# Attention masks added on quarters of TensorE, eps added on GpSimd, and another order of the items

### What is the reference?

```python
xn = layernorm(x)
s = tanh(concat([xn, causal_softmax((xn @ w_dec) @ xn.T) @ xn]) @ w_out.T + b_out)
for l in range(2):                                  # g starts as xn
    q, k, v = split(shift_token(g) @ wqkv[l])       # 8 heads of 64
    q, k = rotary_xpos(l2norm(q) * qs[l], l2norm(k) * ks[l])
    # windows of 64 queries; each sees its own and the window before
    sim = 8 * q @ k.T;  sim[(i < j) | (i > j + 64) | (j == -1)] = -max
    g = g + softmax(sim) @ v @ wo[l]
    h = layernorm(shift_token(g)) * lg[l] + lb[l]   # eps 1e-5 added to the variance
    a, b = split(h @ w1[l] + b1[l])
    g = g + a * gelu(b) @ w2[l] + b2[l]
out = x + s * silu(g)
```

### What was edited?

The mask of a score bank is added by two matmuls, one for each half of the queries; with the two banks these are four matmuls, each with a 64x64 identity and 64 rows of the mask. The mask tile holds the blocks [causal, band, causal, none] in both halves of the partitions. The addition of eps to the variance moves from VectorE to GpSimd. The rotation tables of a layer are made by two items, those of k and those of q, and each rotation waits for its own. A projection waits for the rounded weights before its first matmul and for the rests before the matmul that reads them; for n = 0 the matmul with the rest of the weights comes last. All items get a new order; of that table only the entries around the first projections are shown.

```diff
@@ the order table, the entries that place the first projections @@
-        "x_transpose": [24, 35, 100, 119, 262, 315, 377, 428],
-        "k_project": [42, 67, 132, 207, 268, 322, 392, 445],
-        "q_project": [50, 83, 121, 150, 272, 327, 387, 439],
...
+        "x_transpose": [23, 37, 86, 116, 264, 318, 374, 431],
+        "k_project": [39, 72, 130, 170, 271, 327, 388, 451],
+        "q_project": [48, 94, 122, 148, 274, 331, 384, 441],
...
-        "keep_busy": [..., 27, 28, 29, 36, 37, 38, 40, 44, 45, 47, 48, 49, 52, ...],
+        "keep_busy": [..., 27, 28, 29, 30, 32, 34, 41, 42, 44, 45, 46, 51, ...],
...
-        "token_shift": [26, 39, 105, 123, 265, 317, 379, 433],
+        "token_shift": [26, 59, 89, 121, 267, 320, 376, 433],
-        "exp_table": [199],
+        "exp_table": [305],
-        "in_norm": [20, 32, 94, 106],
-        "hT_rest": [31, 71, 114, 130, 267, 321, 383, 436],
-        "tables": [43, 247],
+        "in_norm": [19, 31, 82, 108],
+        "hT_rest": [35, 77, 103, 131, 269, 324, 380, 435],
+        "tables": [47, 49, 218, 221],
...
-        "split_first": [33, 41, 73],
+        "split_first": [36, 40, 84],
...
@@ -179,7 +179,7 @@
         b2_sb = late_sb[:, columns(LATE, "b2")].rearrange("p (l d) -> p l d", l=LAYERS)
         ident_bf = sb("ident_bf", [P, P], BF16)
         dec_mask = sb("dec_mask", [P, 3 * P], BF16)
-        win_mask = sb("win_mask", [P, TPS, P], BF16)
+        win_mask = sb("win_mask", [P, 2 * P], BF16)
         rope_l = sb("rope_l", [P, LAYERS, 4, TPS, DH])
 
         wqkv_sb = sb("wqkv_sb", [P, LAYERS, 3, INNER])
@@ -425,6 +425,8 @@
 
             def inverse_std(i):
 
+                pool.wait_ge(aggregated, i + 1)
+                pool.tensor_scalar(var_eps[:, i:i + 1], mean_var[:, i, 1:2], EPS, None, ALU.add).then_inc(var_made, 1)
                 pool.wait_ge(var_made, i + 1)
                 pool.tensor_tensor(rstd[:, i:i + 1], var_eps[:, i:i + 1], minus_half[:, 0:1],
                                    ALU.pow).then_inc(rstd_made, 1)
@@ -500,7 +502,7 @@
 
             def win_masks(_):
                 act.wait_ge(late_loaded, 16)
-                act.activation(win_mask[:].rearrange("p t k -> p (t k)"), late_sb[:, columns(LATE, "win_mask")],
+                act.activation(win_mask[:], late_sb[:, columns(LATE, "win_mask")],
                                ACT.Copy).then_inc(win_mask_made, 1)
 
             def round_weights(k):
@@ -670,10 +672,12 @@
             dve.memset(minus_half[:], -0.5).then_inc(filled, 1)
             dve.memset(v_sb[:, :, :, DH:VH], 1.0).then_inc(ones_made, 1)
 
-            def tables(l):
-
+            def tables(m):
+
+
+                l, first = m // 2, (2, 0)[m % 2]
                 dve.wait_ge((rotate_loaded, late_loaded)[l], 16)
-                for i in range(4):
+                for i in (first, first + 1):
                     ins = dve.tensor_tensor(rope_l[:, l, i], rope_sb[:, i],
                                             qk_scale_sb[l][:, i, :].unsqueeze(1).broadcast_to([P, TPS, DH]),
                                             ALU.mult)
@@ -682,8 +686,6 @@
             def variance(i):
                 dve.drain()
                 dve.bn_aggr(mean_var[:, i, :], stats[:, i, :]).then_inc(aggregated, 1)
-                dve.wait_ge(aggregated, i + 1)
-                dve.tensor_scalar(var_eps[:, i:i + 1], mean_var[:, i, 1:2], EPS, None, ALU.add).then_inc(var_made, 1)
 
             def normed(dst, src, i):
                 return dve.tensor_scalar(dst, src, mean_var[:, i, 0:1], rstd[:, i:i + 1], ALU.subtract, ALU.mult)
@@ -748,7 +750,7 @@
 
                 l, s, t, _ = place(n)
                 dve.wait_ge(q_squared, n + 1)
-                dve.wait_ge(tables_made, l + 1)
+                dve.wait_ge(tables_made, 2 * l + 2)
                 if n >= 2:
                     dve.wait_ge(qT_ready, n - 1)
                 dve.tensor_tensor(heads(qa[:, n % 2]), heads(Q), table(l, 0, t), ALU.mult)
@@ -757,7 +759,7 @@
             def k_rope(n):
                 l, s, t, _ = place(n)
                 dve.wait_ge(k_squared, n + 1)
-                dve.wait_ge(tables_made, l + 1)
+                dve.wait_ge(tables_made, 2 * l + 1)
                 if n >= 2:
                     dve.wait_ge(kT_ready, n - 1)
                 dve.tensor_tensor(heads(ka[:, n % 2]), heads(K), table(l, 2, t), ALU.mult)
@@ -923,12 +925,18 @@
 
                 l, s, t, _ = place(n)
                 hi, lo = [h[:, s, t * P:(t + 1) * P] for h in (hT_hi, hT_lo)]
-                pe.wait_ge(w_split[l], WEIGHT_ORDER.index(i) + 1)
+                pe.wait_ge(w_rounded, 3 * l + WEIGHT_ORDER.index(i) + 1)
                 pe.wait_ge(hT_hi_ready, n + 1)
                 pe.matmul(bank, hi, wqkv_hi[:, l, i], start=True, stop=False)
-                pe.matmul(bank, hi, wqkv_lo[:, l, i], start=False, stop=False)
-                pe.wait_ge(hT_lo_ready, n + 1)
-                pe.matmul(bank, lo, wqkv_hi[:, l, i], start=False, stop=True).then_inc(done, 1)
+                if n == 0:
+                    pe.wait_ge(hT_lo_ready, n + 1)
+                    pe.matmul(bank, lo, wqkv_hi[:, l, i], start=False, stop=False)
+                pe.wait_ge(w_split[l], WEIGHT_ORDER.index(i) + 1)
+                last = pe.matmul(bank, hi, wqkv_lo[:, l, i], start=False, stop=n == 0)
+                if n:
+                    pe.wait_ge(hT_lo_ready, n + 1)
+                    last = pe.matmul(bank, lo, wqkv_hi[:, l, i], start=False, stop=True)
+                last.then_inc(done, 1)
 
             def k_project(n):
 
@@ -986,9 +994,14 @@
                         pe.wait_ge(pT_copied, 2 * n - 1 + e)
                     elif e:
                         pe.wait_ge(hT_lo_ready, NT)
-                    pe.matmul(S[e].rearrange("p (j k) -> p j k", j=4), ident_bf[:],
-                              win_mask[:, t, :].unsqueeze(1).broadcast_to([P, 4, P]), start=True,
-                              stop=False, skip_group_check=True)
+
+
+                for e in range(2):
+                    r = slice(e * DH, (e + 1) * DH)
+                    for w, block in ((0, 0 if t else 2), (1, 1)):
+                        pe.matmul(S[e][w * WIN:(w + 1) * WIN].rearrange("p (j k) -> p j k", j=4), ident_bf[r, r],
+                                  win_mask[r, block * WIN:(block + 2) * WIN].unsqueeze(1).broadcast_to([DH, 4, P]),
+                                  start=True, stop=False, skip_group_check=True)
                 for j in range(4):
                     for e in range(2):
                         r = slice(e * DH, (e + 1) * DH)
@@ -1181,12 +1194,10 @@
 
     a, b = np.arange(WIN)[:, None], np.arange(WIN)[None, :]
     causal, band, none = b <= a, b >= a, np.zeros((WIN, WIN), bool)
-    first = np.block([[causal, none], [band, causal]])
-    second = np.block([[causal, band], [band, causal]])
     i, j = np.arange(SEQ)[:, None], np.arange(SEQ)[None, :]
     dec = j < i
     dec[0, 0] = True
-    win = np.where(np.concatenate([first, second], axis=1), 0.0, MASKED)
+    win = np.where(np.tile(np.concatenate([causal, band, causal, none], axis=1), (2, 1)), 0.0, MASKED)
     dec = np.where(np.concatenate([dec[:P, :P], dec[P:, :]], axis=1), 0.0, MASKED)
 
     half_idx = np.arange(0, DH, 2, dtype=np.float32)
```

More of the change, by code:

```diff
@@ L48 @@
 ORDER = {
-        "keep_busy": [1, 2, 3, 4, 5, 6, 7, 8, 9, 11, 12, 13, 15, 17, 18, 19, 22, 23, 25, 27, 28, 29, 36, 37, 38, 40,
-        44, 45, 47, 48, 49, 52, 53, 55, 56, 57, 74, 75, 80, 82, 86, 87, 90, 97, 98, 101, 107, 120, 125, 128],
-        "x_transpose": [24, 35, 100, 119, 262, 315, 377, 428],
-        "k_project": [42, 67, 132, 207, 268, 322, 392, 445],
-        "q_project": [50, 83, 121, 150, 272, 327, 387, 439],
-        "dec_tokens": [61, 143],
-        "dec_query": [63, 141],
-        "v_project": [91, 108, 167, 243, 298, 380, 432, 471],
@@ L57 @@
[L57 to L72, removed]
-        "exp_table": [199],
-        "round_weights": [30, 34, 58, 211, 214, 259],
@@ L95 @@
-        569, 579, 582, 586],
-        "silu_tanh": [521, 564, 588, 593],
-        "in_stats": [10, 14, 76, 79],
-        "in_norm": [20, 32, 94, 106],
-        "hT_rest": [31, 71, 114, 130, 267, 321, 383, 436],
-        "tables": [43, 247],
[L101 to L132, removed]
@@ L133 @@
-        "split_first": [33, 41, 73],
+        "keep_busy": [1, 2, 3, 4, 5, 6, 7, 8, 9, 11, 12, 13, 15, 16, 17, 18, 20, 22, 24, 27, 28, 29, 30, 32, 34, 41,
+        42, 44, 45, 46, 51, 52, 54, 55, 56, 57, 58, 60, 69, 71, 85, 92, 93, 104, 105, 107, 112, 114, 115, 135],
+        "x_transpose": [23, 37, 86, 116, 264, 318, 374, 431],
+        "k_project": [39, 72, 130, 170, 271, 327, 388, 451],
+        "q_project": [48, 94, 122, 148, 274, 331, 384, 441],
+        "dec_tokens": [63, 144],
+        "dec_query": [66, 142],
@@ new lines @@
+        "v_project": [88, 100, 156, 243, 289, 369, 432, 472],
+        "dec_scores": [81, 164],
+        "dec_transpose": [106, 186],
```

(75 more changed lines are left out.)

### What did one profiled run look like?

How to read it: one execution, slowest core, us unless ns; L and a number is a source line. 1 busy time by engine, 2 the same in 40 slices (tenths; PEclk the granted TensorE clock), 3 DMA queues, 4 the chain that set the end, 5 groups by cost and what they waited for, 6 DMA issues and landing times.

```text
span 122.5 us, 3195 instructions; the slowest of 8 cores (120.7 to 122.5 us)
## 1 busy us (share of the span) xinstructions
PE 110.5 (90%) x1118; PEld 87.4 (71%) x1118; DVE 85.6 (70%) x243; ACT 89.0 (73%) x220; POOL 75.6 (62%) x75
## 2 busy tenths in 40 slices
PE   6849699999999989999999999999989899899880
PEld 4536476768698678678876797787668777678660
DVE  1485899999396696679747973897696065854872
ACT  4172819949987898864999799959937969965440
POOL 0300899999996779968966992299899400410300
PEclk9976999999999999999999999999999999999999
DMA  3899984022000000300000001200000040000001
GB/s 63 157 295 313 306 267 142 25 49 46 5 0 0 5 0 0 87 5 0 0 3 8 0 0 30 65 0 0 0 5 0 0 90 3 3 21 5 0 21 43
DMA packets 3743, 6.32 MB, mean 52 GB/s; under 512 B 542, under 2 KB 1694, under 8 KB 3728
## 3 DMA queue, kind: packets, MB, share of 16 engines
q1 hardware_dynamic: 3728, 6.12, 18.5%
HBM read 4.79 MB, written 0.26 MB: 41 GB/s over the span
## 4 chain that ended last, share of the span: by engine, by line
PE 57%; DVE 14%; ACT 11%; issue 11%; DMA 2%; POOL 1%; DVEq 1%; ACTq 0%; POOLq 0%
PE psum L1105 5%; PE psum L1036 5%; PE psum L1053 4%; PE psum L1015 4%; PE psum L1114 3%; PE psum L928 3%; PE psum L989 3%; PE psum L1044 3%; PE psum L1001 3%; ACT prob L571 3%; PE psum L931 3%; PE psum L929 3%; PE psum L1006 2%; DMA x_in<-in_x 2%; ACT L571 2%
## 5 line engine op out<-in xcount | busy, mean ns | idle before, releaser
L429 POOL TENSOR_TENSOR rstd<-var_eps,minus_half 128x1 f32<-128x1 f32 x12 | 6.6, 552 | 21.6 <-DVE var_eps L686 21.5
L571 ACT ACTIVATE prob<-psum,nmax 128x128 f32<-128x128 f32 x64 | 17.8, 384 | 0.1
L468 POOL TENSOR_TENSOR ka<-ka,kb 128x512 f32<-128x512 f32 x8 | 10.2, 1276 | 8.4 <-DVE kb L764 8.4
L449 POOL TENSOR_TENSOR q_rnorm<-q_ssq_c,minus_half 128x8 f32<-128x8 f32 x8 | 13.2, 1650 | 2.6 <-DVE q_ssq_c L745 2.6
L1105 PE MATMUL psum<-hnT,w_sb 128*114 128x128 f32 (+1 forms) x96 | 14.2, 279 | 0.5 <-ACT hnT L595 0.5
L455 POOL TENSOR_TENSOR qa<-qa,qb 128x512 f32<-128x512 f32 x8 | 10.2, 1276 | 5.2 <-DVE qb L755 5.2
L443 POOL TENSOR_TENSOR k_rnorm<-k_ssq_c,minus_half 128x8 f32<-128x8 f32 x8 | 13.2, 1646 | 0.3 <-DVE k_ssq_c L732 0.3
L1105 PEld LDWEIGHTS psum<-hnT,w_sb 128*114 128x114 f32 (+1 forms) x96 | 11.8, 178 | 1.8 <-ACT hnT L595 1.0
L607 ACT ACTIVATE gl<-psum,b_sb 114x128 f32<-114x128 f32 (+1 forms) x24 | 8.3, 366 | 6.3 <-PE psum L1105 6.1
L771 DVE TENSOR_REDUCE nmax<-psum 128x4 f32<-128x512 f32 x16 | 10.7, 682 | 2.4 <-PE psum L1006 2.3
L928 PE MATMUL psum<-wqkv_hi,hT_hi 128*128 128x512 f32 x24 | 11.8, 492 | 0.3 <-ACT hT_hi L523 0.3
(11 more groups left out here) (125 smaller groups left out, 315.5 us busy)
## 6 DMA issues: line engine op xcount, KB each, us to landing
wqkv_sb<-in_wqkv SPq DMA_DIRECT2D x6, 256.0 KB, 9.9
v_mid<-v_sb SPq DMA_DIRECT2D x8, 130.0 KB, 2.5
w_sb<-in_w SPq DMA_DIRECT2D x1, 682.0 KB
wo_sb<-in_wo SPq DMA_DIRECT2D x1, 512.0 KB, 10.6
late_sb<-in_late SPq DMA_DIRECT2D x1, 450.5 KB, 9.8
decode_sb<-in_decode SPq DMA_DIRECT2D x1, 448.0 KB, 7.5
rotate_sb<-in_rotate SPq DMA_DIRECT2D x1, 384.0 KB, 6.1
w_sb<-in_w SPq DMA_DIRECT2D x1, 342.0 KB
```

Of the source, the lines that this page charges most:

```text
L449: pool.tensor_tensor(q_rnorm[:, n % NT, :], q_ssq_c[:, n % 2], minus_half[:], ALU.pow).then_inc(q_rnorm_ready, 1)
L571: ins = act.activation(prob[:, n % 2, e, j * P:(j + 1) * P], S[e][:, j * P:(j + 1) * P], ACT.Exp, bias=nmax[:, n % 2, e, j:j + 1])
```

### How fast was the old version?

| | before |
|---|---|
| median of 3 runs | 124.49 us (124.19 to 124.58) |
| the profiled execution, its own time | 124.5 us |
| span of the slowest core in it | 122.5 us (cores: 120.7 to 122.5) |
| TensorE busy | 110.5 us (90%) |
| ScalarE busy | 89.0 us (73%) |
| VectorE busy | 85.6 us (70%) |
| GpSimd busy | 75.6 us (62%) |
| mask matmuls (line 989) | 16, 4.8 us |
| additions of the rotation parts on GpSimd (lines 455 and 468) | 16, 20.4 us |
| powers of the variances on GpSimd (line 429) | 12, 6.6 us |

### What happened to the run time?

New time over old: 0.9762, so faster.

The changed kernel takes 121.78 us (median of 4 runs, 121.09 to 121.92), the kernel before, beside it, 124.53 us. The ratio is 0.9762 with a 95% interval of 0.9728 to 0.9796: 2.4% faster, about 3.0 us by the ratio. All eight cores are shorter, not only the slowest: cores 0 to 3 took 120.8 to 121.1 us before and 118.5 to 119.9 us after.

A forecast was written before the change was run, and what follows sets the result against it. The prediction took the kernel as bound by TensorE and the handovers around it. Start 0.9 plus masks 1.2 minus eps 0.1, with the order at zero, made 2.0 us saved: 122.5 us, range 121.0 to 124.3.

The forecast's parts named there:

- the masks: Score stages: four mask matmuls on different array quarters take about 0.39 us instead of 0.61; 1.2 us kept of 1.8.
- the start: First projection: needing only the rounded weights, it begins earlier; about 0.9 us of 1.2 reaches the rotation on VectorE.
- part is lost to waits for other engines: Score stages: some wait for ScalarE or VectorE anyway, so 1.2 us of the masks' 1.8 is kept.
- the first projection could begin at the rounded weights: Start: rounded weights were there at 7.12, the projection began at 8.34; fillers before it go in the new order.
- VectorE would take over what was gained: Start: about 0.9 us of the 1.2 was expected to reach the rotation on VectorE.
- the rotation table is ready in time: Start: the second rotation table was claimed ready in time either way, so not to hold up the rotation.
- eps: Normalizations: addition moves to GpSimd, 0.2 to 0.5 us each; up to 0.2 lost on the last; net 0.1 us lost.
- The order: All items: the new order as such was put at zero, give or take 1 us.
- The way to the slower side: Score stages: mask matmuls don't overlap, adding 0.43 us in 8 stages, start's gain lost: 126.5 us; slower 0.12.

### Why the predicted time held although several of its terms did not

The main cause of the gain is the masks on quarters of the array. Put back to whole-array matmuls in the otherwise changed kernel, they leave it at 0.9938 of the time before, against 0.9762 with them; alone in the old kernel they bring 0.9891. So they are worth 1.4 us in the old order and 2.2 us in the new one, of 3.0 in all. The predicted 122.5 us is 0.7 above the measured 121.78, within the range of 121.0 to 124.3. That it came so close is in part luck: the masks brought up to 1.0 us more than their term, and the start nearly its whole 0.9 us less.

**The masks: forecast 1.2 us, measured 1.4 to 2.2. The mechanism was right, the saving in one stage was mis-sized.** The forecast was that four mask matmuls run at once and take 0.39 us instead of 0.61, 0.22 less in each of 8 stages. They took 0.41 instead of 0.60. But the whole stage, from the first mask to the item behind the scores, went from 1.57 to 1.21 us, 0.36 less. What was left out is the gap between whole-array masks and quarter-array scores: the first weights of the scores went in 0.54 us after the masks began, with 0.42 us of idle time on the weight path, and now they go in at once. That would make 2.9 us in 8 stages; 1.5 come out in the old order and 2.1 in the new (on core 6, from the first rotation to the last addition of the output, 108.73 to 107.26 us and 108.55 to 106.44). The forecast that part is lost to waits for other engines held in part. In the fifth and the seventh stage of the old order TensorE's next item is a transpose of values that VectorE has not finished, and 0.2 us of each saving turns into waiting; in the new order these two stages take 1.21 us. The other part is no wait for an engine: behind a whole-array matmul the quarter-array masks start later than whole-array ones did, 0.34 us after it instead of 0.24 in the third stage of the old order, so some of the gap moved in front of the masks. Counted from the last matmul before the masks to the item behind the scores, the saving on core 6 is 1.8 us in the old order and 2.2 in the new, close to what comes out.

**The start: forecast 0.9 us, measured under 0.1 in the mean of the eight cores. Two steps failed: that the first projection could begin at the rounded weights, 1.2 us earlier, and that VectorE would take over what was gained.** From the first statistics to the first rotation the eight cores took 6.91 us on average before and 6.85 after; the best, core 7, gained 1.07 and the worst, core 5, lost 0.83. The projection did start earlier: on core 6 the first projection began 5.20 us after the first statistics before and 4.56 after, and the squares behind it 6.19 and 5.59, which is 0.6 us. The rotation on VectorE began 6.82 and 6.45 us after them, only 0.37 earlier. Timeline of the changed kernel, core 6:

```profile
6.26 0.62 ACT L512 ACTIVATE wqkv_hi<-wqkv_sb 128x512 fp32r<-128x512 f32 x1
...
6.81 0.59 DVE L717 TENSOR_TENSOR hT_lo<-psum,hT_hi 64x128 fp32r<-64x128 f32 x2
...
7.54 0.30 PE L922 MATMUL psum<-ident,xn 128*128 128x128 f32 x1 [1.30 <-DVE hT_lo L717]
...
7.67 0.47 PE L930 MATMUL psum<-wqkv_hi,hT_hi 128*128 128x512 f32 x1
...
8.64 0.89 DVE L681 TENSOR_TENSOR rope_l<-rotate_sb 128x128 f32<-128x128 f32 x4
8.70 0.60 ACT L535 ACTIVATE k_sq<-psum 128x512 f32<-128x512 f32 x1 [0.94 <-PE psum L935]
...
9.56 0.69 DVE L765 TENSOR_TENSOR ka<-psum,rope_l 128x512 f32<-128x512 f32 x1
```

The rounded weights are there at 6.88, but the second tile's transpose stands before the projection in TensorE's queue, and the code lets it wait until VectorE has made the rest of the first tile, at 7.40. So the projection starts at 7.67. It started 4.55 or 4.56 us after the first statistics on seven of the eight cores, and of the 1.2 us that the forecast counted from the weights about half was never to be had. The other step is the claim that the rotation table is ready in time. The squares are done at 9.30, but VectorE makes both tables, all four products until 9.53, before it starts the rotation at 9.56. The tables were split into two items and then both placed in front. Where the second piece of the weights lands late, the gain is gone: on core 2 VectorE waits for it and starts the tables at 9.11, and the rotation began 6.62 us after the first statistics before and 6.97 after. Over all the kernels run, with the early projection and without it, this stretch on core 6 was 6.45 to 7.00 us and 6.66 to 6.90 us, so nothing of the forecast 0.9 us stands out from the differences between runs.

**eps: forecast 0.1 us lost in all, measured 0.9% lost in the old order. The price of one addition was right, the place was misread.** It takes 0.22 us, within the estimate of 0.2 to 0.5. On the last normalization, from the end of the statistics to the normalizing step, 1.10 us became 1.25, as forecast. What was missed is that GpSimd works through from 11.5 to about 37 us in the old order and never waits for another engine, so what is added there delays what stands behind it in its queue: two additions put it 0.68 us later at 18 us. With all parts in the old order the kernel took 0.9962 of the time before, and with eps back on VectorE 0.9872. In the new order GpSimd waited 0.50 us for VectorE at 21 us when VectorE still had the additions; with the additions on GpSimd, and the table items and the first projection changed too, that wait is gone, and the same stretch of its queue takes 10.83 us instead of 11.08.

**The order: forecast zero, give or take 1 us, measured zero by itself, and about 2% in company. The step that failed is adding the order up as a term of its own.** Alone it measured 0.9986. But all the other parts in the old order measured 0.9962 and in the new one 0.9762. About half of that is eps: with it back on VectorE the old order measured 0.9872. Of the rest, the part of the masks is seen on core 6, where they bring 2.1 us in the new order and 1.5 in the old one: in the new order only one stage stands directly behind a projection or the feed-forward part, against four in the old one, and the two waits for the normalized values are gone.

**What stays open.** With the old masks put back the whole change keeps 0.8 us of its gain (0.9938). Core 6's two stretches show 0.2 of it (6.82 + 108.73 and 6.77 + 108.55); where the rest lies was not found. Whether eps on GpSimd is a gain, free or a small loss in the new order wasn't measured. One place speaks against it: in the third score stage TensorE waits for a normalization, and from the first mask to the next item it is 1.60 us in the whole change and 1.25 in the kernel with the masks and the new order but eps on VectorE. With the masks on quarters, the three small parts together bring 0.4 us there in core 6's stretch from the first rotation on (106.84 to 106.44), and the intervals of the two ratios, 0.9776 to 0.9853 and 0.9728 to 0.9796, touch. Which of the three it is, if it is real, is not known. Nor was the new order's own effect taken apart into single moves.

**The way to the slower side** was that the four mask matmuls run one after the other. They do not: the four end 0.41 us after the first began. The 126.5 us given for this case does not follow from its own figures either: 0.43 us in 8 stages on top of 124.5 is 127.9, and with the same two thirds kept as on the faster side 126.8.

### What carries over to other kernels?

Look at what stands between instructions of unlike shape, not only at their durations: masks in the shape of the scores saved 0.19 us of matmul and nearly as much again of the gap in front of the scores' weights. Then look at what stands in front of the reshaped matmul, for there a part of the gap can come back. Before moving even a 0.2 us operation to another engine, look for the stretches in which that engine never waits; 62% busy over the span hid a stretch of some 25 us in which it never waited for another engine. And measure a new order together with the change that it was made for: here it was worth nothing alone and 2% in company.

### What did the runs show that was not expected?

A whole-array matmul followed by quarter-array weight loads left the weight path idle for 0.42 us; the first score matmul began 0.52 to 0.54 us after the masks in all 8 stages before, and 0.21 to 0.24 us after them now. Behind a projection on the whole array, quarter-array masks began 0.32 to 0.53 us after its last matmul, and whole-array masks 0.24. And quarter-array masks of 512 columns took 0.40 us each and 0.41 us for four.

On GpSimd the addition of one number per partition lasts 0.22 us, but its successor, which reads the result, starts 0.29 to 0.31 us after it began (15.76 to 16.05, 17.60 to 17.91), while a power followed by a multiplication loses nothing between them (16.05 + 0.57 against a start at 16.59). Two additions made the queue 0.68 us later, 0.25 more than their durations.
